# Weight sums of a seven-product feed-forward made by casting loads and accumulating transfers, with a reordered attention step, start and end

## What was changed

From group 1 on, the three sums of a pair are made without VectorE. `pool_sums` loads one addend of each sum straight from HBM into AS[p], with a cast from int32 (three loads, issued behind the two loads of the chunks). `pool_sums2` waits for those and for the chunks, and issues three transfers that read the other addend from the chunks in SBUF and add it into AS[p]. Pair 0's are issued behind the last S item of the first half, pair 1's behind the loads of pair 2, pair 2's behind the last S item of the second half. VectorE keeps j 3 and 4, and j 3 waits for the three transfers, because it overwrites what they read. Group 0 is as before.

Three more changes: in layer 0's attention the update of the state leaves `heads` and is put later as `state`, and the steps of a token tile come in another order; at the start the first x tile is loaded ahead of the three constants; at the end the last two tiles of y are stored in halves.

```diff
-    for _s in ("k0", "k1", "o0", "q0", "q1", "o1", "v0", "v1"):
+    for _s in ("k0", "k1", "q0", "q1", "o0", "o1", "v0", "v1"):
...
+    def weights_done(f, g, p):
+        return 33 * f + (5 * (p + 1) if g == 0 else 2 * (3 * g + p) + 11)
+    def sums_done(e, f, g, p):
+        if g:
+            e.wait_ge(S[f"as_a{p}"], 48 * (3 * f + g))
...                                                     # pe_quad
-        e.wait_ge(S["v_as"], 5 * (12 * f + 3 * g + p + 1))
+        e.wait_ge(S["v_as"], weights_done(f, g, p))
+        sums_done(e, f, g, p)
...                                                     # pe_l0
             scores(t, 1)
+            proj("q0", t + 1)
+            state(t, 0)
+            proj("q1", t + 1)
+            heads(t, 1)
+            scores(t, 2)
             if t:
                 wo("o0", t - 1)
-            proj("q0", t + 1)
-            heads(t, 1)
-            scores(t, 2)
-            proj("q1", t + 1)
+            state(t, 1)
             if t:
                 wo("o1", t - 1)
             heads(t, 2)
             proj("v0", t + 1)
+            state(t, 2)
             proj("v1", t + 1)
...                                                     # dve_w
         if j == 3:
...
-            e.wait_ge(S["v_as"], 5 * (12 * f + n) + 3)
+            if g:
+                sums_done(e, f, g, p)
+            else:
+                e.wait_ge(S["v_as"], weights_done(f, g, p) - 2)
...                                                     # dve_beside_quad
+        elif g < 3 and q == 1 and p == 2:
+            pass
         elif q == 0 and p == 0:
-            for k, j in (((), ((1, 2), (1, 3)), ((1, 4),), ((2, 0), (2, 1)))[slot]):
-                dve_w(e, f, g, k, j)
+            for j in ((), (), (3,), (4,))[slot]:
+                dve_w(e, f, g, 1, j)
         elif q == 0 and p == 1:
-            for j in ((), (2, 3), (4,), ())[slot]:
+            for j in ((), (), (3, 4), ())[slot]:
                 dve_w(e, f, g, 2, j)
...
         elif p == 1:
             if g < 3:
-                for j in ((), (0, 1), (2,), (3,))[slot]:
+                for j in ((), (), (3,), (4,))[slot]:
                     dve_w(e, f, g + 1, 0, j)
...                                                     # GpSimd
+    def pool_sums(e, f, g, p):
+        for t, h in ((1, 1), (2, 0), (0, 0)):
+            e.dma_start(out=u(AS[p] + t * 1024, 1024),
+                        in_=bass.AP(gu_h[f // 2], (6 * g + 2 * p + h) * 262144,
+                                    [[2048, 128], [1024, 2], [1, 512]]),
+                        max_dma_last_dim=8192).then_inc(S[f"as_l{p}"], 16)
+    def pool_sums2(e, f, g, p):
+        e.wait_ge(S[f"as_l{p}"], 48 * (3 * f + g))
+        for h in (2 * p, 2 * p + 1):
+            e.wait_ge(S[f"gu{h}"], 16 * (4 * f + g + 1))
+        for t, h in ((1, 1), (2, 0), (0, 1)):
+            e.dma_start(out=ap3(U, UW, AS[p] + t * 1024, [[512, 2], [1, 512]]),
+                        in_=ap3(U, UW, chunk(2 * p + h) + 512, [[1024, 2], [1, 512]]),
+                        accum_op=ALU.add, max_dma_last_dim=4096).then_inc(S[f"as_a{p}"], 16)
...                                                     # pool_behind_quad, q == 1
+            if g < 3:
+                pool_sums(e, f, g + 1, p)
+                if p == 2:
+                    pool_sums2(e, f, g + 1, 1)
...                                                     # pool_run
             elif w[0] == "S":
                 pool_w2(e, w)
+            if w[0] == "Q" and w[3:] == (1, 0) and w[2] == 0 and w[1] != 2:
+                pool_sums2(e, w[1], w[2] + 1, 0)
+            elif w[0] in "PS" and w[2] < 3 and (w[3:] == (0, 3) if w[0] == "S" else w[3] == 7 and (w[2] or w[1] == 2)):
+                pool_sums2(e, w[1], w[2] + 1, 0)
+            elif w[0] in "PS" and w[2] < 3 and (w[3:] == (1, 3) if w[0] == "S" else w[3] == 15):
+                pool_sums2(e, w[1], w[2] + 1, 2)
...                                                     # SyncE
-        for dst, src in ((IDN, identb), (MSK, maskb)):
-            e.dma_start(out=dst[:], in_=src[:, :]).then_inc(S["d_c"], 16)
-        e.dma_start(out=sm(C_BQK, 16), in_=bqk_h[:, :]).then_inc(S["d_c"], 16)
         for i in range(NTL):
...
+            if i == 0:
+                for dst, src in ((IDN, identb), (MSK, maskb)):
+                    e.dma_start(out=dst[:], in_=src[:, :]).then_inc(S["d_c"], 16)
+                e.dma_start(out=sm(C_BQK, 16), in_=bqk_h[:, :]).then_inc(S["d_c"], 16)
```

More of the change, by code:

```diff
@@ L88 @@
         "v_gs", "v_us", "a_ss", "v_hs", "v_as", "v_bs0", "v_bs1", "v_ha", "v_ws", "v_rc", "o_w2", "v_rf",
+        "as_l0", "as_l1", "as_l2", "as_a0", "as_a1", "as_a2",
         "p_q", "a_ex", "v_mn", "a_ln", "v_sp", "p_v", "a_v", "d_kt", "d_qt", "d_ot",
@@ L693, in heads, with state @@
             m.then_inc(S["p_os"], 1)
-            if t == 15:
-                return
+        def state(t, g):
+            m3 = 3 * t + g
             if m3:
@@ L1272, in dve_beside_quad @@
             if g < 3:
-                for j in ((), (0, 1), (2,), (3,))[slot]:
+                for j in ((), (), (3,), (4,))[slot]:
                     dve_w(e, f, g + 1, 0, j)
-        elif g < 3:
-            for k, j in ((), ((0, 4),), (), ((1, 0), (1, 1)))[slot]:
-                dve_w(e, f, g + 1, k, j)
         elif f == 3 and slot == 3:
@@ L1287, in dve_beside_first @@
         elif f == 1 and p == 1:
-            for k, j in ((), ((0, 4), (1, 0)), ((1, 1),), ())[slot]:
-                dve_w(e, f, k, 2 - 2 * k, j)
+            if slot == 1:
+                dve_w(e, f, 0, 2, 4)
         elif p == 0:
@@ L1293, in dve_beside_first @@
         elif p == 1:
[L1294 to L1298, removed]
-        else:
-            for k, j in (((0, 2),), ((0, 3), (0, 4)), (), ((1, 0), (1, 1)))[slot]:
-                dve_w(e, f, 1, k, j)
+            for j in ((1,), (2, 3, 4), (), ())[slot]:
+                dve_w(e, f, 0, 2, j)
+        else:
+            for j in ((), (3,), (4,), ())[slot]:
+                dve_w(e, f, 1, 0, j)
             if f == 0 and slot in (1, 2):
@@ L1627, in dve_l0 @@
             sadd(t, 0)
-            if t:
-                res("o0", t - 1)
+            mn("q0", t + 1)
+            fin("q0", t + 1)
             den(t, 1)
-            mn("q0", t + 1)
+            mn("q1", t + 1)
             mask(t, 2)
@@ L1634, in dve_l0 @@
             norm(t, 1)
+            fin("q1", t + 1)
             sadd(t, 1)
-            fin("q0", t + 1)
-            mn("q1", t + 1)
+            if t:
+                res("o0", t - 1)
             den(t, 2)
             rec(t, 2)
-            fin("q1", t + 1)
             norm(t, 2)
+            if t:
+                res("o1", t - 1)
             sadd(t, 2)
             if t:
-                res("o1", t - 1)
                 stats(t - 1)
@@ L1952, in sync_prog @@
             for r in range(4):
-                e.wait_ge(S["v_rf"], PAIRS7[3, 3, q, r] + 1)
+                j = PAIRS7[3, 3, q, r]
+                if (q, r) == (1, 3):
+                    for late in range(2):
+                        for k in range(2):
+                            i, c = 11 + 4 * k, 512 * (k ^ late)
+                            if late:
+                                e.wait_ge(S["v_rf"], j + 1)
+                            else:
+                                e.wait_ge(S["v_rc"], 2 * j + k + 1)
+                            e.dma_start(out=y[i * 128:i * 128 + 128, c:c + 512],
+                                        in_=R[:, i * D + c:i * D + c + 512]).then_inc(S["d_y"], 16)
+                    continue
+                e.wait_ge(S["v_rf"], j + 1)
                 for i in (8 * q + r, 8 * q + r + 4):
@@ L1956, in sync_prog @@
                                 in_=R[:, i * D:i * D + D]).then_inc(S["d_y"], 16)
-        e.wait_ge(S["d_y"], 16 * NTL)
+        e.wait_ge(S["d_y"], 16 * NTL + 32)
     with nc.Block() as blk:
```

## The computation

```python
def _L0_ffn_ref(x, w_gate, w_up, w_down):      # weights are int32, scaled by 1/127
    gate = jnp.einsum('bsd,hd->bsh', x, wg)
    up = jnp.einsum('bsd,hd->bsh', x, wu)
    h = jax.nn.silu(gate) * up
    return jnp.einsum('bsh,dh->bsd', h, wd)    # hidden size 3072
...
x = x + 0.5 * _L0_ffn_ref(_layernorm(x, axis=-1), L0_ffn_w_gate, L0_ffn_w_up, L0_ffn_w_down)
x = x + _L0_attn_ref(_layernorm(x, axis=-1), L0_attn_Wq, ...)   # linear attention, causal, 16 heads
x = x + 0.5 * _L0_ffn_ref(_layernorm(x, axis=-1), ...)
x = x + 0.5 * _L1_ffn_ref(_layernorm(x, axis=-1), ...)
x = x + _L1_attn_ref(_layernorm(x, axis=-1), L1_attn_Wq, L1_attn_bq, ...)  # softmax attention
x = x + 0.5 * _L1_ffn_ref(_layernorm(x, axis=-1), ...)
```

## The kernel as it stood

| | us |
|---|---|
| time, median of 3 runs | 2507.19 (2505.79 to 2508.96) |
| the profiled execution, its own time | 2509.63 |
| its span | 2507.9 |
| TensorE busy (matmul) | 2446.1 (98%) |
| VectorE busy | 1734.1 (69%) |
| ScalarE busy | 833.0 (33%) |
| GpSimd busy | 263.4 (11%) |
| software DMA queue (GpSimd's): packets, MB, share of 16 engines | 30128, 90.19, 22.4% |
| the sums and differences of the weights on VectorE (L1197) | 160.7, 240 instructions, 685 ns each |
| mean granted TensorE clock, eight cores | 0.995 to 0.999 of full speed |

### Profiler output for the unedited kernel

The page is one execution under the profiler, slowest core; times in us unless marked ns, Lnnn a source line. Parts: engine busy times, 40 slices in busy tenths (PEclk is TensorE's granted clock), DMA queues, the critical chain, the costliest instruction groups (busy, mean ns, idle before and its releaser), DMA issues.

```text
span 2507.9 us, 37377 instructions; the slowest of 8 cores (2497.6 to 2507.9 us)
## 1 busy us (share of the span) xinstructions
PE 2446.1 (98%) x12140; PEld 1114.0 (44%) x12140; DVE 1734.1 (69%) x2541; ACT 833.0 (33%) x1431; POOL 263.4 (11%) x210
## 2 busy tenths in 40 slices
PE   6999999999999999999999999999999999999998
PEld 3444444444444444444444444444444444444443
DVE  5777776668776877777877777662344536678776
ACT  4323333544443233335523333451122121233332
POOL 0002121000000012220001222100000000011222
PEclk9999999999999999999999999999999999999999
DMA  9233234753345212213512222460011382322213
GB/s 209 45 52 46 31 51 69 122 94 64 62 68 100 41 36 51 43 34 68 98 35 45 51 35 42 84 118 1 18 34 26 51 124 40 60 36 46 51 26 135
DMA packets 208170, 153.01 MB, mean 61 GB/s; under 512 B 175472, under 2 KB 175600, under 8 KB 207984
## 3 DMA queue, kind: packets, MB, share of 16 engines
q0 software_dynamic: 30128, 90.19, 22.4%
q1 hardware_dynamic: 177856, 60.45, 12.1%
HBM read 189.41 MB, written 8.39 MB: 79 GB/s over the span
## 4 chain that ended last, share of the span: by engine, by line
PE 85%; DVE 6%; issue 3%; DMA 3%; ACT 2%; SPq 0%; DVEq 0%; POOLq 0%; ACTq 0%; POOL 0%
PE P L406 39%; PE P L470 12%; PE P L524 9%; PE P L818 5%; PE P L636 4%; PE P L806 4%; PE P L783 2%; PE P L537 2%; PE P L365 2%; PE P L374 2%; PE P L651 1%; PE P L762 1%; DVE SS L1350 1%; DMA U<-gu_h 1%; DMA U<-U 1%
## 5 line engine op out<-in xcount | busy, mean ns | idle before, releaser
L406 PE MATMUL P<-XT,U 128*128 128x512 bf16 x2784 | 646.6, 379 | 0.9 <-DVE XT L1158 0.9
L406 PE MATMUL P<-U 128*128 128x512 bf16 x2088 | 494.3, 379 | 3.5 <-DVE U L1343 2.2
L406 PEld LDWEIGHTS P<-XT,U 128*128 128x128 bf16 x2784 | 272.4, 98 | 329.6 <-issue 1.4
L470 PE MATMUL P<-U 128*128 128x512 bf16 x1680 | 374.2, 379 | 10.2 <-DVE R L1385 5.2
L406 PEld LDWEIGHTS P<-U 128*128 128x128 bf16 x2088 | 199.6, 98 | 256.3 <-issue 32.1
L901 ACT ACTIVATE P<-P 128x512 f32<-128x512 f32 x254 | 147.8, 582 | 436.9 <-PE P L406 244.2
L470 PEld LDWEIGHTS P<-U 128*128 128x128 bf16 x1680 | 161.7, 98 | 216.4 <-issue 30.5
L524 PE MATMUL P<-U 128*128 128x512 bf16 x1152 | 251.7, 379 | 0.0
L1350 DVE TENSOR_TENSOR SS<-P,SS 128x1024 f32<-128x1024 f32 x174 | 212.5, 1223 | 55.8 <-PE P L406 55.6
L1775 POOL TENSOR_TENSOR R<-SS,R 128x1024 f32<-128x1024 f32 x80 | 188.0, 2350 | 360.9 <-DVE SS L1372 360.9
L1761 POOL DMA_DIRECT2D U<-gu_h x96 | 52.0, 544 | 1540.9 <-PE P L406 800.6
(11 more groups left out here) (109 smaller groups left out, 2324.6 us busy)
## 6 DMA issues: line engine op xcount, KB each, us to landing
U<-gu_h POOLq DMA_DIRECT2D x96, 512.0 KB, 7.1
U<-dn_h POOLq DMA_DIRECT2D x16, 1536.0 KB, 13.8
R<-x SPq DMA_DIRECT2D x16, 512.0 KB, 11.3
y<-R SPq DMA_DIRECT2D x16, 512.0 KB, 3.6
U<-wk_h POOLq DMA_DIRECT2D x2, 1024.0 KB, 10.6
U<-wq_h POOLq DMA_DIRECT2D x2, 1024.0 KB, 10.6
U<-wv_h POOLq DMA_DIRECT2D x1, 2048.0 KB, 23.4
U<-wo_h POOLq DMA_DIRECT2D x1, 2048.0 KB, 17.4
```

What stands on the lines that cost most here:

```text
L406: m = e.matmul(out, u(w0 + dc * 128, 128), mov(dc), start=start and dc == 0, stop=stop and dc == 3, skip_group_check=True)
L470: m = e.matmul(out, u(sta(p), 128), u(mov(p), 512), start=start and p == 0, stop=p == 2, skip_group_check=True)
```

## Expected

The prediction took TensorE (busy 2446 of 2508 us) to bound the kernel, with VectorE mattering only where it holds TensorE up. 2507 - 13 of gains + 72 of queue delay = 2566; it predicted 2565 us, range 2492 to 2630.

## On the chip

Run time went up by 6.3%.

The changed kernel is slower: 2660.06 and 2675.54 us, against a median of 2507.57 us for the kernel before in the same comparison, a ratio of 1.063 (95% interval 1.0585 to 1.0673). Its other three runs (2732.83 to 3075.31 us) had one die at a lower clock, and such runs of any kernel are left out of the figures here. The forecast was 2565 us, so the direction was right and the size was not.

The account below looks back on a forecast made before the run.

Parts of the forecast that it names:

- The queue: At group changes, pair 1's accumulating transfers end near 891 us behind pair 2's loads; VectorE, wanting them at 883.4, is 7.8 late.
- The price of one late transfer: At each of 12 group changes VectorE's delay, less slack, costs TensorE about 6 us: 72 us.
- 1.5 us of slack: At a group change, some 1.5 us of VectorE's 7.8 us delay was taken not to reach TensorE.
- The gains: Fewer down-projection waits, later state update, earlier x load and half stores at the end: together about 13 us.
- The waits of the down-projections for VectorE: At group changes, taking sums off VectorE can give back the 5.2 us that down-projections wait for it.
- the state update's 6.4 us: In the attention, the later state update can give back most of 6.4 us waited for the state's addition.
- The half stores at the end: At the kernel's end, storing in halves gives perhaps 0.7 us.
- The first x tile ahead of the constants: At the start, loading x ahead of three constants brings the start forward by some 1.4 us.
- The forecast's other side: At group changes, transfers don't queue behind pair 2's loads or land before 884; only gains remain, 2494 us; faster given 0.36.

## Looking back

### Why the direction was right and the size too small

**The main cause.** The time grew from about 2508 to 2660 us because pair 1's accumulating transfers were issued behind the five loads of pair 2 on the one software queue, so that VectorE, in order, waited for them in the middle of a quad, and TensorE behind it. This came at each of the twelve group changes, where the three pairs of weight chunks of the next group are loaded. With those transfers issued ahead of the loads, and nothing else changed, the kernel took 2544 us (the middle one of three runs; ratio to before 1.0135, interval 1.0099 to 1.0172): some 116 of the 152 us were the place in the queue. What TensorE waited for in front of the down-projections, its largest wait, fell from 98.0 to 13.9 us on the slowest core.

**The queue, right as a mechanism and partly in size.** The prediction laid pair 1's transfers behind pair 2's loads and had them end 17 us after the first of those loads was issued, with VectorE 7.8 us late. At seven of the twelve group changes that is what came: from the first load to VectorE's going on it took 17.2 to 17.8 us (at one of them from 1050.31 to 1067.61), and VectorE had waited 7.87 to 8.38 us. At the other five it took 19.9 to 23.2 us, with waits of 10.53 to 13.15. Three of these are the changes at which GpSimd had been held for pair 0's loads, so that pair 1's loads went out late as well; why it took longer at the last two changes of the first feed-forward is open. That the seven fit so well is in part luck. By the prediction's own terms pair 2's loads land at 874.0 + 8.4 + 4.7 = 887.1 us and not at 886.5, which makes VectorE 8.4 us late; and it reckoned with a steady 165 GB/s, where the DMA engines moved 104, 202 and 149 GB/s in three stretches of 6 us. That the order on the queue counts the runs show: at the group change shown, the order of issue alone moved the wait from 7.93 us to none.

**The price of one late transfer, too small: the step that failed.** The prediction took 1.5 us of slack off VectorE's delay and charged TensorE 6 us per group change, 72 us in all. Measured were 9.4 us of stall per change and 27.9 us of slower matmuls besides. It had three errors.

- The slack was not there, and the delay was larger. At ten of the twelve changes TensorE lost 0.3 us more than VectorE had waited (8.24 after 7.93), and only at the other two, where another kind of matmul (L535) stood behind it, 2.7 us less. The stalls add up to 112.6 us over the twelve changes, after 9.6 us of delay each in place of 7.8. The chain VectorE's addition, ScalarE's silu, ScalarE's seed of the next bank ran straight into TensorE; the 0.23 us that TensorE had waited for that chain in the kernel before said that its slack was nil, and the prediction quoted this number and subtracted 1.5 us of slack nonetheless, for which no row was given.
- The stalls cost more than their length. Behind the stall of 8.24 us the granted clock read 0.50 and 0.73 in two stretches of 6 us, where it had been 1.00 in the same work before; the 72 matmuls of down-projection behind it took 18.64 us, while the kernel before needed 15.9 us for 72 of them (3.40 and 12.46, with an idle 0.36 between). TensorE's busy time for the same 12140 matmuls rose by 27.9 us, 2.3 for each change if all of it is put down to the twelve stalls. The prediction had no term for it. The granted clock was already at 0.92 in the stretch in which TensorE stopped, and at 0.50 in the next, in which it began again.
- Two more kinds of wait were left out. Pair 0's sums come late at the first group change of three feed-forwards, which holds TensorE up for 12.7 us. And the loads of the down-projection weights, issued behind pair 2's transfers, come late at four places, 9.5 us.

The 72 matmuls in the kernel before, and the wait of 0.23 us in front of them:

```profile
887.08 3.40 PE L470 MATMUL P<-U 128*128 128x512 bf16 x15 [0.23 <-ACT P L901]
...
890.83 12.46 PE L470 MATMUL P<-U 128*128 128x512 bf16 x57 [0.36 <-DVE R L1385]
```

With 112.6, 22.2 and 27.9 in place of 72, the sum is 162.7. The span grew by 150.6 us; the difference, some 12 us, is the balance of the smaller waits, of which the state's 6.4, most of the transposes' 5.8 and 3.6 of the down-projections' went, and a few in the attention came.

**The gains, right in sum and wrong in parts.** About 13 us were forecast. The kernel that left the sums of groups 1 to 3 out altogether and kept the other changes took 2499.11 us, so all gains together are 8 to 10 us. The waits of the down-projections for VectorE fell from 5.2 to 1.6 us, as forecast. With the three other changes alone the state update's 6.4 us did go, but the attention as a whole gave only about 3: new waits for VectorE, 3.3 and 2.8 us, took their place. The time was 2506.61 and 2510.96 us in two runs, against 2507.8 to 2512.5 before. The half stores at the end gave somewhat more than the 0.7 us forecast: from the end of VectorE's last addition to the end of the span it took 4.4 us before and 3.1 after.

The first x tile ahead of the constants gave nothing where 1.4 us were forecast. Timeline of the changed kernel's start, VectorE and TensorE:

```profile
5.50 1.29 DVE L1107 BATCH_NORM_STATS2 SM<-R 128x6 f32<-128x512 f32 x2 [4.30 <-DMA R<-x]
...
13.16 1.29 DVE L1107 BATCH_NORM_STATS2 SM<-R 128x6 f32<-128x512 f32 x2 [6.06 <-DMA R<-x]
...
14.68 0.80 DVE L1131 TENSOR_SCALAR U<-R,SM 128x1024 bf16<-128x1024 f32 x1
...
15.63 1.01 PE L358 MATMUL P<-IDN,U 128*128 128x128 bf16 x8 [15.63 <-DVE U L1131]
```

The first tile's statistics start at 5.50 us in place of 11.22, but VectorE's program has the second tile's statistics (13.16) ahead of the first tile's normalisation (14.68), so TensorE starts at 15.63 us, against 15.39 before.

**The forecast's other side.** "The transfers don't queue behind the loads, and the time is 2494 us" did not happen, but the kernel with pair 1's transfers ahead of the loads is close to its test: it is still slower than before, 2544 us. Even its two quickest cores, at a granted clock of 0.996 and 0.998, had spans of 2510.1 and 2509.6 us, against 2497.6 to 2507.9 for all cores of the kernel before. So these transfers gained nothing even without that queueing. There was little to gain: leaving the sums out gave no more than 10 us.

**What stays open.** The 36 us by which the kernel with pair 1's transfers first stayed above the one before are only in part accounted for. In its profiled execution (2551 us) the granted clock of the slowest core was 0.81 from 30 to about 206 us, and its TensorE was busy for 2477.2 us, against 2440.5 on the quickest core (span 2509.6): 36.7 of the 40 us between the two. But in its other two runs (2544 and 2534 us) no core's mean clock was under 0.992, and of those there is no trace. Whether the change brings that lower clock about was not tried, nor was a kernel that issues pair 0's transfers later at the first group change.

### What to carry to other kernels

Before work is moved from an engine with slack to a queue, read the row of what the busiest engine waits for that engine (here 5.2 us for 108 instructions, and leaving all of them out gave 8 to 10). When a transfer has a deadline, add up every byte issued ahead of it on its queue, not its own size, and issue it ahead of loads that are not needed until later (here VectorE waited 7.93 us behind the five loads and not at all ahead of them). Where the next link already shows even a short wait (0.23 us here), charge it the whole delay of an engine that waits in order (at ten of the twelve changes TensorE lost 0.3 us more than VectorE had waited), and charge a stall of TensorE with its own length plus the slow restart behind it (here 9.4 us and up to 2.3 us for each change).

### What the runs showed that was not expected

- GpSimd stood idle for 2.60 and 5.08 us between the issues of pair 1's 256 KB transfers with `dynamic_dma_scratch_size` at 2048, and not at all with 4096 (whole span: 88.2 and 0.4 us in front of L1793). The time was the same (2660 us, and 2656 in the one run with 4096).
- A casting load of 256 KB behind others landed 10.4 us (median) after issue, an accumulating transfer between two places of SBUF 5.7 us, and 4.9 with pair 1's issued ahead of pair 2's loads; issuing one accumulating transfer takes GpSimd 1.2 us, a casting load of a chunk 0.54 in the kernel before.
- GpSimd's own order matters beside the queue's. Where it waits for pair 0's loads before it issues their transfers (three of the twelve changes), it stands for 11.5 to 13.4 us, and pair 1's loads go out behind them; TensorE waits 12.7 us there in all for pair 0's sums.
